# One turn of the next batch and one product of values each moved a step later in local attention

## What was changed

Of the next batch's four turns, the last moves from the second step to the third, where it comes first. The first product of values moves from the third step to the fourth. That shifts the places in the ring: SUMS is now job 7 of a batch and takes the bank of job 3 (LAST), where it was job 8 and took that of the first turn. The wait ahead of the next batch's first scores names three turns instead of four.

```diff
     due = [[QK, QK + 1, QK + 2, LAST],
-           [TURN, TURN + 1, TURN + 2, TURN + 3, SUMS, GROUP],
-           [SPREAD, SPREAD + 1, QK + 3, V, GROUP + 1],
-           [V + 1, OUT, GROUP + 2]]
+           [TURN, TURN + 1, TURN + 2, SUMS, GROUP],
+           [TURN + 3, SPREAD, SPREAD + 1, QK + 3, GROUP + 1],
+           [V, V + 1, OUT, GROUP + 2]]
     order = sum(due, [])
...
                         if s + 1 == STEPS and left >= 1:
-                            for f in range(TURN, V):
+                            for f in (TURN, TURN + 2, TURN + 3):
                                 pe.wait_ge(*ring.empty(*turn(i, u, f)))
```

## What the kernel has to compute

```python
h = shift_token(x)
q, k, v = split(h @ wqkv, 3)              # 8 heads of 64
q = l2norm(q) * qs
k = l2norm(k) * ksc
q, k = rotary_xpos(q, k)
# windows of 64, each looks at itself and the one before
sim = einsum('bhwid,bhwjd->bhwij', 8 * bq, bk)
sim = where((i < j) | (i > j + 64) | (j == -1), -finfo.max, sim)
out = einsum('bhwij,bhwjd->bhwid', softmax(sim), bv)
x = x + out @ wo
```

## The kernel as it stood

| what | value |
|---|---|
| median of three runs | 1843.27 us (1842.94 to 1844.73) |
| profiled execution: its own time, its span | 1842.88 us, 1840.7 us |
| TensorE, VectorE, ScalarE, GpSimd busy over the span | 87%, 71%, 57%, 30% |
| from 1158 to 1178 us, inside the first local layer: TensorE, VectorE, ScalarE, GpSimd busy | 18.96, 17.49, 17.06, 16.58 of 20 us |
| granted TensorE clock in that stretch | 1.00 |

### Profiler output for the unedited kernel

The page is one execution under the profiler, slowest core; times in us unless marked ns, Lnnn a source line. Parts: engine busy times, 40 slices in busy tenths (PEclk is TensorE's granted clock), DMA queues, the critical chain, the costliest instruction groups (busy, mean ns, idle before and its releaser), DMA issues. The chain is left out here.

```text
span 1840.7 us, 32659 instructions
## 1 busy us (share of the span) xinstructions
PE 1603.3 (87%) x10953; PEld 873.0 (47%) x11001; DVE 1299.8 (71%) x3515; ACT 1052.6 (57%) x2283; POOL 551.6 (30%) x634
## 2 busy tenths in 40 slices
PE   5777999996699999999999879987799986999974
PEld 4532444433455555555555556664566653333332
DVE  5637788857766666666666868866788756789847
ACT  2322666667555555555555558873488740677764
POOL 0306565510100000000000168834588512433200
PEclk9786999997799999999999999998999996899995
DMA  5224333201100000000000000001100001322100
GB/s 159 41 37 127 79 70 63 62 2 47 36 1 7 7 1 7 6 1 25 1 1 1 1 6 1 0 1 45 42 5 0 1 14 27 82 46 53 32 2 23
DMA packets 60239, 53.46 MB, mean 29 GB/s; under 512 B 9610, under 2 KB 52798, under 8 KB 59974
## 3 DMA queue, kind: packets, MB, share of 16 engines
q1 hardware_dynamic: 59238, 51.30, 11.8%
q10 hardware_dynamic: 864, 0.39, 0.1%
HBM read 30.57 MB, written 1.05 MB: 17 GB/s over the span
## 5 line engine op out<-in xcount | busy, mean ns | idle before, releaser
L1763 DVE CUSTOM_DVE_ANT_0 minus_s_l2x<-s_ps_l2x,mask_b_l2x 128x512 f32<-128x512 f32 x256 | 166.6, 689 | 182.1 <-PE s_ps_l2x L1979 182.1
L1888 ACT ACTIVATE probs_l2x<-minus_s_l2x,nmax_l2x 128x512 f32<-128x512 f32 x256 | 182.7, 714 | 187.3 <-DVE nmax_l2x L1763 187.2
L1061 DVE CUSTOM_DVE_ANT_0 junk_l1x<-s_ps_l1x,mask_b_l1x 128x512 f32<-128x512 f32 x256 | 166.3, 687 | 50.5 <-PE s_ps_l1x L1262 46.3
L1064 DVE TENSOR_REDUCE nmax_l3x<-s_ps_l3x 128x1 f32<-128x512 f32 x256 | 163.7, 683 | 32.4 <-PE s_ps_l3x L1262 30.3
L1123 ACT ACTIVATE pT_l1x<-st_ps_l1x 128x1024 f32<-128x1024 f32 x128 | 131.0, 1024 | 79.9 <-PE st_ps_l1x L1247 79.5
L1836 DVE COPY pT_l2x<-t_ps_l2x 128x512 f32<-128x512 f32 x256 | 164.3, 683 | 0.5 <-PE t_ps_l2x L1988 0.5
L1988 PEld LDWEIGHTS t_ps_l2x<-consts,probs_l2x 128*128 128x128 f32 x1024 | 109.6, 141 | 98.7 <-issue 87.2
L1988 PE MATMUL t_ps_l2x<-consts,probs_l2x 128*128 128x128 f32 x1024 | 139.8, 279 | 1.9 <-ACT probs_l2x L1888 1.9
L2574 POOL TENSOR_TENSOR rn_l2a_first<-ssc_l2a_first,consts 128x16 f32<-128x16 f32 x28 | 108.6, 3879 | 34.1 <-DVE ssc_l2a_first L2601 33.5
L2744 ACT ACTIVATE probs_l2a<-minus_s_l2a,nmax_l2a 128x128 f32<-128x128 f32 (+1 forms) x256 | 105.9, 417 | 10.4 <-DVE nmax_l2a L2649 9.0
L2649 DVE CUSTOM_DVE_ANT_0 minus_s_l2a<-s_ps_l2a,consts 128x128 f32<-128x128 f32 (+1 forms) x256 | 66.8, 316 | 50.9 <-PE s_ps_l2a L2859 46.4
(11 more groups left out here) (533 smaller groups left out, 3763.0 us busy)
## 6 DMA issues: line engine op xcount, KB each, us to landing
mask_i_l1x<-in_mask SPq DMA_DIRECT2D x8, 512.0 KB, 4.1
maskT_i_l1x<-in_mask_t SPq DMA_DIRECT2D x8, 512.0 KB, 4.9
kT_l1x_first<-parts_l1x_first SPq DMA_DIRECT2D x60, 64.0 KB
kT_l3x_first<-parts_l3x_first SPq DMA_DIRECT2D x60, 64.0 KB
q_l1x<-parts_l1x_first SPq DMA_DIRECT2D x90, 32.0 KB
q_l3x<-parts_l3x_first SPq DMA_DIRECT2D x90, 32.0 KB
ctxT_l0x<-in_ctxT SPq DMA_DIRECT2D x9, 256.0 KB, 3.2
rows_l0x<-in_ctx SPq DMA_DIRECT2D x9, 256.0 KB, 4.1
```

What stands on the lines that cost most here:

```text
L1061: dve.tensor_tensor_reduce(out=junk[w][:], in0=s_ps[w][:], in1=mask_b[b % 2][:, j, :], scale=-1.0, scalar=3e38, op0=ALU.add, op1=ALU.min, ...
L1064: dve.tensor_reduce(to, s_ps[w][:], AX.X, ALU.max, negate=True).then_inc(m.s_drained[w].sem, 1)
L1763: dve.tensor_tensor_reduce(out=minus_s[n % 4][:], in0=s_ps[n % 2][:], in1=mask_b[b % 2][:], scale=-1.0, scalar=3e38, op0=ALU.add, op1=ALU. ...
L1888: act.activation(probs[n % 4][:], minus_s[n % 4][:], ACT.Exp, bias=nmax[:, b % 2, n:n + 1], scale=-1.0, accum_out=sums[:, b % 2, j, h:h + ...
```

## Forecast, written ahead of the run

TensorE was taken to bound local attention (busy 18.96 of 20 us). Loop batches: -0.45 + 0.7 + 0.86 = +1.1 us, 13 us in twelve; seventh and last batches add 5; of 16 to 18, 16 taken: 1859 us, between 1851 and 1865.

## Timing with the edit

The kernel now needs 0.89% more time.

| what | before | changed |
|---|---|---|
| median (lowest to highest), 4 runs each | 1844.0 us (1842.94 to 1845.9) | 1860.0 us (1857.05 to 1862.32) |
| ratio, 95% interval | | 1.0089 [1.0074, 1.0104] |
| profiled execution: time, span | 1842.88, 1840.7 us | 1857.05, 1854.8 us |
| mean granted TensorE clock of the profile | 0.936 | 0.938 |

The changed kernel is slower by 16 us. The profiled execution is the fastest of the four, so the traces show 14.1 us of span and not all of the 16.

What follows compares the result with a forecast made beforehand.

Steps and rivals of the forecast that it cites:

- Second step: GROUP, the product after SUMS, takes the first turn's bank and starts at about 1178.4 instead of 1178.84: 0.45 us won.
- Third step: GROUP + 1 waits for the moved turn's drain behind the exponentials; TensorE idles 1.1 us, step 0.7 us longer.
- Fourth step: TensorE is full there and takes the first product of values' 0.86 us on top.
- Loop batch: Sum of the second, third and fourth steps: +1.1 us per loop batch, 13 us for twelve.
- Seventh batch: In each layer's seventh batch QK + 3 is empty, so the new wait is longer: about +1.9 us each.
- the prediction's other two terms: Third step: the moved turn (0.48 us) replaces the first product of values (0.86 us).
- Eighth batch: Last batch of each layer: about +0.6 us.
- The way to the other side: Moved turn's drain doesn't hold GROUP + 1; only 0.45 us idle goes in fourteen batches: 1837 us; faster by over 0.2%: 0.07.
- general allowance: Whole sum: 16 us taken from 16 to 18, since part of the wait may cover work that stood still elsewhere.

## Afterwards

### Why the time came out as predicted, and where the sum was off

Main cause: the changed kernel is 16 us slower (1844.0 to 1860.0) because the third step's product of probabilities and values stands four places behind the moved turn in the ring's order, so it takes the turn's PSUM bank, and ScalarE drains that turn only behind its four exponentials. TensorE, the engine that sets the pace, idles 1.06 us there in each loop batch and 1.98 us in each seventh one. With the changed kernel as it is, but with that one drain put ahead of the exponentials, the time was 1845.03 us, against 1843.84 us of the kernel before (ratio 1.0005 [0.9996, 1.0015]).

Point by point (lengths of steps are means of two batches of the first local layer):

- Second step 0.45 us shorter, since the sums no longer wait and the next product still waits for the first turn. Right in size: 5.66 to 5.22 us.
- Third step 0.7 us longer, with TensorE idle 1.1 us. Right: 4.51 to 5.18 us, and 1.06 us idle.
- Fourth step 0.86 us longer by the product of values. Nearly: 5.07 to 5.86 us, 0.79. In one of the loop's two batches the step grew by 0.86 us; in the other, where the loop jumps back, by 0.72, as it had been 0.14 us longer there before (5.14 against 5.00). That length isn't a loss in itself: the product leaves the third step, and with it alone moved the kernel took 1847.38 us, 3.5 us over before.
- Loop batch +1.1 us, 13 us in twelve. Right: 1.03 us for each of the six batches of the first layer, which makes 12.4 us for twelve.
- Seventh batch about +1.9 us, by a longer wait of the third step's product. Mis-sized: +1.33. The wait is long (1.98 us), but the same product had waited there before, 0.36 us for VectorE to drain the bank that it then took (the first SPREAD's). So the third step grows by 1.19 us, where 1.9 with the prediction's other two terms makes 1.5; and the second step gives back 0.64, where the prediction had 0.45. The product before, and then changed:

```profile
1221.64 0.65 PE L2847 MATMUL ring_l2a<-pT_l2a,wk_l2x_first 128*64 128x256 f32 x4 [0.36 <-DVE o_l2a L2630]
```

```profile
1228.15 0.65 PE L2847 MATMUL ring_l2a<-pT_l2a,wk_l2x_first 128*64 128x256 f32 x4 [1.98 <-ACT kT_l2a L2722]
```

- Eighth batch about +0.6 us. This step failed: it took 0.09 us less. The prediction gives no working for the 0.6; the only source that it names is the wait for a drain behind the exponentials, as in the other batches. But the moved turn isn't used in the eighth batch, and the drain of an unused job is a bare semaphore increment with no activation (L2707). The traces show such increments ahead of activations that stand before them in the program. In the changed kernel the eighth batch's second and third product of probabilities and values start at

```profile
1240.10 0.65 PE L2847 MATMUL ring_l2a<-pT_l2a,v_l2a 128*64 128x256 f32 x4 [0.29 <-ACTq L2707]
...
1243.26 0.65 PE L2847 MATMUL ring_l2a<-pT_l2a,v_l2a 128*64 128x256 f32 x4
```

  while the exponentials that stand ahead of the two increments in ScalarE's program end at 1241.72 and 1244.88, each some 1.6 us later:

```profile
1241.28 0.44 ACT L2744 ACTIVATE probs_l2a<-minus_s_l2a,nmax_l2a 128x192 f32<-128x192 f32 x1
...
1244.44 0.44 ACT L2744 ACTIVATE probs_l2a<-minus_s_l2a,nmax_l2a 128x192 f32<-128x192 f32 x1
```

  In the kernel before, the later of the two products had even waited 1.13 us for VectorE to drain the first SPREAD:

```profile
1236.95 0.65 PE L2847 MATMUL ring_l2a<-pT_l2a,v_l2a 128*64 128x256 f32 x4 [1.13 <-DVE o_l2a L2630]
```

  That wait is gone with the new bank, but the fourth step's transposes then wait 0.90 us for the exponentials, so nothing is gained: from the third step's first scores to these transposes it takes 4.13 us, where it took 4.09.

- The way to the other side: were the third step's product not held, 0.45 us of idle time would go in each of fourteen batches and the time be 1837 us. The runs without that wait show that this failed as well: 1845.03 us with the moved turn drained ahead of the exponentials, 1849.28 us with the moved turn two places later in its step. The 0.45 us by which the second step is shorter are the 0.48 us of work that have left it, and not idle time. The wait for ScalarE's drains is 1.26 us there before (1.05 ahead of the sums and 0.21 behind them) and 1.26 us after: giving the sums a free bank moved the wait to the next job of the list. So the 0.45 us were right in the sum, as a length of the step, and wrong here, as idle time.

The total came out at 1860.0 us where 1859 were predicted, but the sum under it was too high: 18 us by its terms, against 15.06 us that the two layers lose in the traces. Three terms make up the 3.3 us, by twice the first layer's values: 0.8 us in the loop, 1.1 in the seventh batches, 1.4 in the eighth. The prediction took 16 and not 18 by a general allowance that none of these terms stands behind, and the medians differ by nearly 2 us more than the two profiled executions do (16.0 against 14.2). So the mechanism of the loop batches was foreseen, and that the total came within 1 us is in part luck.

The Trainium skill says in "PSUM — Partial Sum Buffer", section "Engine vs sequencer instructions", that ScalarE's queue is a strict FIFO and that matmuls start in program order. The trace agrees: the moved turn's drain stood behind the exponentials until 1186.72, and TensorE stood idle for 1.06 us ahead of the product that needed the bank, with no matmul started that comes later in its program. The same section sets semaphore operations apart as run by the sequencer, which doesn't wait for earlier instructions to complete; the unused drains of the eighth batch agree, released while earlier activations ran until 1241.72 and 1244.88.

"Perfetto Trace Analysis" in the Trainium skill, section "Optimization Strategy", takes a gap that repeats on the engine that should be saturated as a sign that buffers may be short. The trace has such gaps (1.26 and 1.06 us in each batch), and with the moved turn drained ahead of the exponentials the second went away with four banks as before, so here the order of the drains was enough. Whether a fifth bank would have done it too was not tried.

What stays open is small. TensorE stands idle where the loop jumps back, for 0.40 us with the moved turn drained early and for 0.56 us with only the product of values moved, which is part of the 1.2 and 3.5 us that these two kernels lose against the one before. The traces show how it comes about. Ahead of the jump TensorE waits until ScalarE has drained both products of values (L2726). In these two kernels and the one before, its first scores behind a jump start 0.63 to 0.75 us after the second of these drains ends (twelve jumps, among them 1168.36 to 1169.00 before, 1167.83 to 1168.47 with the product of values alone, 1170.78 to 1171.43 with the early drain). Between the two batches of the loop's body 0.15 to 0.20 us are enough where TensorE waits for that drain (1147.63 to 1147.78 with the product of values alone). In the changed kernel the drain ends 1.11 us ahead of the scores (1171.77 to 1172.88), and TensorE has no gap. So a drain that comes late at the end of the loop costs about half a microsecond more than the same drain inside the body (an estimate from 0.64 and 0.15). The rows before,

```profile
1167.79 0.57 ACT L2726 ACTIVATE wk_l2x_first<-ring_l2a 128x512 f32<-128x512 f32 x1
...
1169.00 0.49 PE L2857 MATMUL s_ps_l2a<-kT_l2a,q_l2a 64*128 64x128 f32 x4
```

and the drains with the product of values alone and with the early drain:

```profile
1166.77 1.06 ACT L2726 ACTIVATE wk_l2x_first<-ring_l2a 128x512 f32<-128x512 f32 x2
```

```profile
1169.73 1.05 ACT L2726 ACTIVATE wk_l2x_first<-ring_l2a 128x512 f32<-128x512 f32 x2
```

What the 0.64 us consist of isn't shown, and no kernel that drains the products of values earlier was tried.

### What to carry to other kernels

In a ring of banks, moving a job changes whose bank it takes and who takes its bank, and the same for every job between its old and its new place. Look up for each of these pairs when the draining engine gets to it, counting what stands ahead in its program. A wait that vanishes in front of one job is only a gain if the next job in the in-order list doesn't wait for the same engine; compare the idle time of the step, and not its length. A copy that frees the pacing engine's next bank belongs ahead of longer work on the draining engine, if that work's result isn't needed sooner (here 1860.0 to 1845.03 us).

### What the runs showed of the hardware

One output product of the same sixteen matmuls, the last of the first local layer, took 3.52 us in the profile of the kernel before and 2.02 us in that of the changed one. TensorE's timeline before, and then the stretch around it (columns as in the first fence), whose granted clock of 0.66 says that part of it ran at the lower of the two levels, 1.2 GHz, after TensorE had stood idle for 1.32 us and worked only in short pieces for some us before:

```profile
1244.97 3.52 PE L2835 MATMUL ring_l2a<-wo_l2a,o_l2a 128*128 128x128 f32 x16 [1.32 <-DVE o_l2a L2630]
```

```profile
1244.00:1249.00 5.00, 3.52 (x16) 3.36 (x16) 1.25 (x3) 0.00 (x0) 0.00 (x0) 0.66 0.00 0
```

The same two views of the changed kernel; the clock is 1.00, 2.4 GHz, throughout:

```profile
1252.25 2.02 PE L2835 MATMUL ring_l2a<-wo_l2a,o_l2a 128*128 128x128 f32 x16 [1.32 <-DVE o_l2a L2630]
```

```profile
1250.00:1256.00 6.00, 3.57 (x25) 3.07 (x26) 2.61 (x7) 0.27 (x2) 0.00 (x0) 1.00 0.00 0
```

The waits ahead of it are the same (1.32 us) in both. It took 3.30 us with the moved turn two places later in its step, and 2.02 us with the early drain, with the product of values alone and in the slowest kernel (the turn moved alone, 1862.51 us), so it isn't tied to the slower or the faster kernels. In the second local layer the profiles of the kernel before and of the changed one have one step each at a lower granted clock (0.72 before, 0.77 changed), 1.61 us longer than in the first layer, at different places: part of each ran at 1.2 GHz, shortly after TensorE had stood idle for 1.70 us (before, at 1339.08) and 1.98 us (changed, at 1475.84). Such a wait needn't bring it: behind the same 1.98 us in the first layer (at 1228.15) the clock stayed at 1.00. So 1.5 or 1.6 us of a difference between two profiles can be the clock at one place, and a sum by steps of one layer doesn't see it.
